# POOL adds exponentials in instructions of 1024 columns instead of 512

### Which function is being tuned?

```python
q, k, v = heads(x @ Wq), heads(x @ Wk), heads(x @ Wv)
scores = jnp.einsum('bhnd,bhmd->bhnm', q, k) / sqrt_dk
scores = jnp.where(mask, scores, -jnp.inf)          # mask: adj, one per batch
attn = jax.nn.softmax(scores, axis=-1)
out = jnp.einsum('bhnm,bhmd->bhnd', attn, v)
...
x = _layernorm(x + jax.nn.relu(out) @ Wo, axis=-1)
```

### What was edited?

Each quad is added in two instructions over two heads (128 x 1024 elements) in place of four over one head. The elements, the waits and the one increment after the last instruction stay.

```diff
-                for i in range(HG):
-                    ins = pool.tensor_tensor(probs_sum[g][:, i, :], so_far[:, i, :], probs_t[:, slot_of(g, t), i, :],
-                                             ALU.add)
+                for i in range(0, HG, 2):
+                    ins = pool.tensor_tensor(probs_sum[g][:, i:i + 2, :], so_far[:, i:i + 2, :],
+                                             probs_t[:, slot_of(g, t), i:i + 2, :], ALU.add)
                 ins.then_inc(probs_summed, 1)
```

### What did one profiled run look like?

One profiled execution on the slowest core, in us unless ns is written; L12 is line 12 of the kernel. 1 busy time (PEld: TensorE's weight loads), 2 busy tenths in 40 slices (PEclk: granted clock), 3 DMA queues, 4 the chain that ended last, 5 costly groups with the idle time before them and its releaser, 6 DMA issues.

```text
span 736.2 us, 12529 instructions
## 1 busy us (share of the span) xinstructions
PE 694.9 (94%) x3672; PEld 408.7 (56%) x3672; DVE 568.6 (77%) x1477; ACT 597.9 (81%) x1156; POOL 534.7 (73%) x430
## 2 busy tenths in 40 slices
PE   7789999999999999999999999999999999999983
PEld 6454556555655555566555555665565556555422
DVE  3687788888888888788888978788897888887412
ACT  3159888989898898989888898979889898989871
POOL 4008887868788787878888787878878787988821
PEclk9789999999999999999999999999999999999896
DMA  7767664546648565675757566665846567480101
GB/s 224 168 165 138 140 161 116 172 109 173 158 105 205 121 185 109 168 145 129 181 123 198 110 169 127 157 153 122 215 106 179 105 187 150 96 169 4 58 30 57
DMA packets 98947, 102.80 MB, mean 140 GB/s; under 512 B 40000, under 2 KB 66112, under 8 KB 98880
## 3 DMA queue, kind: packets, MB, share of 16 engines
q1 hardware_dynamic: 97792, 100.95, 57.8%
q10 hardware_dynamic: 1088, 1.05, 0.4%
HBM read 34.60 MB, written 8.39 MB: 58 GB/s over the span
## 4 chain that ended last, share of the span: by engine, by line
PE 80%; DVE 7%; ACT 5%; issue 4%; DMA 2%; POOL 1%; SPq 0%; ACTq 0%; POOLq 0%; DVEq 0%
PE ps_st L423 17%; PE ps_pv L439 16%; PE ps_s L406 15%; PE ps_short L473 9%; PE ps_short L503 7%; PE ps_short L486 6%; DVE ps_s L642 5%; PE ps_short L452 4%; PE ps_st L427 3%; ACT probs_t L554 2%; PE ps_short L462 2%; ACT ps_st L564 2%; DVE lo_q L656 1%; PE ps_short L493 1%; DMA k_pack<-lo_k 1%
## 5 line engine op out<-in xcount | busy, mean ns | idle before, releaser
L642 DVE CUSTOM_DVE_ANT_0 ps_s<-ps_s,mask 128x512 f32<-128x512 f32 x512 | 352.1, 699 | 105.3 <-PE ps_s L406 101.2
L554 ACT ACTIVATE probs_t<-ps_st 128x512 f32<-128x512 f32 x512 | 304.4, 600 | 76.8 <-PE ps_st L423 61.6
L751 POOL TENSOR_TENSOR probs_sum<-probs_sum,probs_t 128x512 f32<-128x512 f32 x248 | 315.6, 1302 | 12.7 <-ACT probs_t L554 8.2
L406 PE MATMUL ps_s<-k_pack,q_pack 96*128 96x512 f32 x512 | 230.9, 452 | 11.7 <-DVE row_max L642 10.6
L564 ACT CAST ps_st<-mask_t 128x512 f32<-128x512 bf16 x384 | 229.3, 597 | 3.1 <-DMA mask_t<-mask 0.7
L423 PE MATMUL ps_st<-q_pack,k_pack 97*128 97x512 f32 x512 | 225.4, 443 | 5.2 <-ACT ps_st L564 5.2
L751 POOL TENSOR_TENSOR probs_sum<-probs_t 128x512 f32<-128x512 f32 x124 | 155.0, 1279 | 94.4 <-ACT probs_t L554 94.4
L423 PEld LDWEIGHTS ps_st<-q_pack,k_pack 97*128 97x128 f32 x512 | 97.5, 191 | 107.3 <-ACT ps_st L564 48.0
L439 PE MATMUL ps_pv<-probs_t,v_sb 128*32 128x512 f32 x1024 | 129.7, 601 | 0.7 <-ACT attn_t L593 0.7
L406 PEld LDWEIGHTS ps_s<-k_pack,q_pack 96*128 96x128 f32 x512 | 100.2, 196 | 34.8 <-DVE row_max L642 21.6
L642 DVE DVE_READ_ACCUMULATOR2_ANT row_max<- 128x1 f32 x512 | 72.1, 141 | 0.0
(11 more groups left out here) (97 smaller groups left out, 722.2 us busy)
## 6 DMA issues: line engine op xcount, KB each, us to landing
adj_in<-in_adj SPq DMA_DIRECT2D x32, 512.0 KB, 4.1
q_pack<-hi_q SPq DMA_DIRECT2D x64, 256.0 KB, 4.2
k_pack<-hi_k SPq DMA_DIRECT2D x64, 256.0 KB, 5.5
q_pack<-lo_q SPq DMA_DIRECT2D x32, 256.0 KB, 3.7
k_pack<-lo_k SPq DMA_DIRECT2D x32, 256.0 KB, 5.9
y<-in_x SPq DMA_DIRECT2D x16, 512.0 KB, 3.7
out<-y SPq DMA_DIRECT2D x16, 512.0 KB, 3.4
x_in<-in_x SPq DMA_DIRECT2D x30, 256.0 KB, 3.3
```

The costliest lines, as they stand in the source:

```text
L406: pe.matmul(ps_s[n % 2][:, :], q_pack[b.parity][0:ROWS, g * HG + i, t * P:(t + 1) * P], k_pack[b.parity][0:ROWS, g * HG + i, :], start=Tru ...
L554: act.activation(probs_t[:, slot_of(g, t), i, :], ps_st[n % ST_BANKS][:, :], ACT.Exp, scale=SCALE).then_inc(probs_ready, 1)
L642: dve.tensor_tensor_reduce(ps_s[n % 2][:, :], ps_s[n % 2][:, :], mask[b.parity][:, t, :], 1.0, -3.0e38, ALU.add, ALU.max, row_max[b.parity ...
L751: ins = pool.tensor_tensor(probs_sum[g][:, i, :], so_far[:, i, :], probs_t[:, slot_of(g, t), i, :], ALU.add)
```

### How fast was the old version?

| | before |
|---|---|
| median of 3 runs | 734.59 us (734.48 to 735.07) |
| profiled execution | 738.1 us, span 736.2 us |
| TensorE (PE) | 694.9 us busy, 94% |
| ScalarE (ACT) | 597.9 us, 81% |
| VectorE (DVE) | 568.6 us, 77% |
| GpSimd (POOL) | 534.7 us, 73% |
| POOL's additions (L751) | 372 instructions, 470.6 us |

### Faster or slower?

The kernel now needs 1.9% more time.

The changed kernel takes 748.81 us (median; 745.76 to 748.89), the kernel before 734.54 us beside it: 14.3 us more, a ratio of 1.0186 with a 95% interval of 1.0158 to 1.0214. The profiled execution of after took 748.76 us with a span of 747.0 us. That of before, at 738.1 us, was 3.6 us slower than the median beside after, so the two spans differ by only 10.8 us.

What follows compares the result with a forecast made beforehand. The prediction took TensorE to bound the kernel (busy 94%, 80% of the chain); about 2 us for each of some 15 batches made 30 us, half taken back left about 14, so 748 us, range 737 to 762.

Steps and rivals of the forecast that it cites:

- POOL's saving buys almost nothing, at most 1 us: POOL's 186 fewer instructions: ScalarE shows no wait for POOL, TensorE waits 4.0 us in all, so at most about 1 us gained.
- VectorE waits for the running POOL instruction to end: VectorE's shift and mask operations end only after POOL's running addition, about 1.26 us long before, about 2.5 us with 1024 columns.
- All SBUF-only operations of VectorE are shut out: VectorE's SBUF-only operations, read from the shift's timeline, were all taken to wait for the running POOL instruction to end.
- The shift's delay of 1.2 us is on the path in full, because TensorE already waits 0.84 us for `lo_k`: Shift ends 1.2 us later; behind it stand `lo_k` and TensorE's transpose of the maxima, already waiting 0.84 us: on the path.
- Some 0.8 us of the third mask operation reaches TensorE: Mask operation at 294.43 waits 1.2 to 1.4 us more; with only two score banks some 0.8 us reaches TensorE.
- The fourth mask operation moves by some tenths: Mask operation at 300.28, 1.55 us long, already waits almost a whole addition and may change by some tenths either way.
- Half of 2 us per batch comes back, since a delay lets ScalarE get ahead: About 2 us in each of some 15 batches, 30 us; half taken back for TensorE's 48.0 us of seed waits: about 14.

### Why was the prediction right about the time, and where its steps missed?

The main cause is shown: two VectorE operations in 14 of the 16 batches wait for the end of a POOL addition, and that instruction became 2.38 us long instead of 1.28. One is the shift of the layer norm (128x4, from mean and deviation), the other the third of a batch's four mask operations (128x512). A quad is one sum on POOL, over four heads of one row block. With long additions only in the quad that the shift meets, the kernel took 745.66 us against 735.35; only in the quad that the third mask operation meets, 738.88 against 735.31; with all additions long but both operations out of their way, 734.98 against 735.31.

- *POOL's saving buys almost nothing, at most 1 us.* Right in the main. POOL was busy 26.7 us less and waited that off. With half of the sums long, away from the two operations, the time was 736.39 us against 735.35, ratio 1.000. With four of six long, all but the two that meet the operations, it was 733.66 against 735.35; how much of these 1.7 us is POOL's saving stays open, as the fourth mask operation also became shorter there (1.39 us for 1.55).
- *VectorE waits for the running POOL instruction to end.* Right in its core: the shift grew from 1.13 to 2.23 us, where 1.2 more were foretold, and the third mask operation by 1.1 us to 1.92, where 1.2 to 1.4 more were. The Trainium skill, page "SBUF — State Buffer", section "Who interferes with whom", says that a VectorE instruction with two SBUF inputs contends with a GpSimd instruction that reads SBUF, and so does one in a mode that uses two ports, where whoever issues first has the shared port pair for the whole instruction. The trace agrees for the shift, which has two inputs in SBUF and ends 0.02 us after the addition. The mask is a `tensor_scalar` from SBUF to SBUF and ends 0.3 us after the addition; that it runs in such a mode no run here shows.
- *All SBUF-only operations of VectorE are shut out.* Too broad. The reciprocal from SBUF to SBUF took 0.25 us in the middle of the second of two additions that ran without a gap from 310.66 to 315.36 in the trace after. The layer norm's statistics kept 0.416 us in the median, and `lo_k`, VectorE's subtraction behind the shift with one input in SBUF and one in PSUM, 0.69. The same section of the Trainium skill excepts an instruction with at most one SBUF input outside the two-port modes, and these rows agree.
- *The shift's delay of 1.2 us is on the path in full, because TensorE already waits 0.84 us for `lo_k`.* This step failed. Of the 1.1 us, 0.62 reached the stretch behind the shift. The 0.84 us was a gap ahead of the weight load for the transposed row maxima that stands there anyway: with the shift taken off VectorE it still was 0.8 us, with the releaser "issue" (nothing that the profile shows). In the kernel before, `lo_k` had ended 0.52 us ahead of that weight load, and this slack took the rest. TensorE's matmuls began to wait for `lo_k` only after the change, some 0.56 us in each of 13 batches.
- *Some 0.8 us of the third mask operation reaches TensorE.* Nearly: the stretch behind it grew by 0.60 us, and TensorE's matmul waited 0.34 us for a row maximum at that place.
- *The fourth mask operation moves by some tenths.* Mis-sized: it fell from 1.55 to 0.53 us, as an addition ended 0.25 us after its start. Only 0.31 us of that came back to the batch.
- *Half of 2 us per batch comes back, since a delay lets ScalarE get ahead.* The size was about right (half of the sum of 30 us is 15; 14 was written), the reason wrong. TensorE's waits for ScalarE's seeds, the masks that it writes into the score banks, did not shrink (48.0 us before, 49.9 after). What kept the batch at 0.91 us instead of 2 were the smaller terms above: 0.62 + 0.60 - 0.31. Two errors, a shift priced at about twice its cost and a refund from the wrong place, cancelled: that 748 stands so near 748.81 is luck.

### What carries over to other kernels?

Before instructions are merged on an engine with slack, look for who waits for one of them to end: here a merge that saved POOL 26.7 us cost the kernel 14.3 us. A short operation whose median is far above its minimum (four columns, 1.13 us against 0.16) points to such a wait, and taking the waiting operations out of POOL's way gave the whole loss back: the shift was multiplied on POOL itself, the mask operation moved to a moment when POOL is idle. A releaser in the list of waits is a guess where the same gap stands with "issue" elsewhere; check the matmul's own wait, not the weight load's alone, and when the operation named had ended.

### What was not expected of the hardware?

- Twice the columns did not take twice the time on POOL: 2.384 us for 1024 columns against 1.282 for 512, so 0.18 us less for each merged pair.
- Where POOL's additions follow each other without a gap, a waiting mask operation gets in at the boundary between two of them, and POOL is held in its turn: its longest addition was 1.568 us before and 2.589 after, 0.2 to 0.3 us above the median, and in each trace 28 additions lie over 0.12 us above it, all of them beside a mask operation.
- How much a wait costs depends on where it falls: the same 1.1 us more in length cost 10.3 us over the kernel at the shift, 3.6 us at the third mask operation, where the fourth one's shorter wait gave part back.
